# A post-norm decoder layer in float32 on one core: cross queries projected beside the first output projection, with laid-out inputs and a new order of cross attention

## The diff under test

- The cross queries leave the attention loop. A new function replaces the first output projection: per tile of 128 tokens it makes the output projection and the norm, transposes the result, projects the four groups of queries, sums their squares for the norms, transposes them, and stores high part, low part and norms in DRAM. Its weights, those of the query projection now among them, come through two staging slots of 512 KB.
- Cross-attention loads queries and norms by sequence and group (Q in the order). The context and the experts' weights are handed over with their axes turned, so their transposes on TensorE go. The context's high and low parts (cx) are made by ScalarE and GpSimd straight from the loaded tile.
- The probabilities have four buffers in place of two, and CROSS_ORDER is rewritten.

```diff
-SPLIT = ("x", "ctx", "qT", "kT", "v")
+WORK = ("x", "q", "qT", "k", "kT", "v")
+SPLIT = ("x", "qT", "kT", "v")
 SUMS = ("sq",)
 
...
 
 CROSS_ORDER = """
-    pT00 pT01 s1 l10 q2 pT02 e10 l11 sqq2 q3 qT2 pv0 e11 qT3 sqq3 o0 s2 l20 ctx0' pT10 ctx1' pT11 e20 l21
-    pT12 ctx2' x0' s3 e21 pv1 k0' o1 pT20 l30 pT21 k1' sqk0' e30 pT22 sqk1' l31 k2' q0' e31 sqk2' pv2 qT0'
-    o2 q1' sqq0' pT30 kT0' pT31 kT2' pT32 sqq1' kT1' s0' qT1' pv3 l00' l01' o3 e00' v0' e01' v2' v1' kT3'
+    kT3 e00 l01 Q0' v0 s1 e01 l10 e10 l11 Q1' v1 pT00 e11 pT01 v2 pT02 s2 cx0' l20 cx1' pv0 o0 l21 Q2' e20 e21 s3 l30
+    pT10 pT11 k0' e30 pT12 pv1 sqk0' l31 Q3' pT20 k1' o1 e31 pT21 k2' sqk1' pT22 pv2 sqk2' o2 pT30 pT31 pT32 kT0' kT1'
+    pv3 kT2' s0' l00' o3
 """
 SELF_ORDER = """
...
+    P_BUFS = GROUPS if cross else 2
...
+            def load_context(j, part):
+                wait(sp, c_ready, C_PARTS * (j - 1) + part + 1)
+                tiles = slice(part * C_TILES, (part + 1) * C_TILES)
+                sp.dma_start(c_raw[:, tiles, :], context[j].rearrange("(t p) s -> p t s", p=P)[:, tiles, :]
+                             ).then_inc(c_in[part], 16)
+
+            def load_queries(j, g):
+                wait(sp, s_free, PER_GROUP * (unit(j - 1, g) + 1))
+                heads, tokens = slice(g * PER_GROUP, (g + 1) * PER_GROUP), bass.ds(j * SEQ, SEQ)
+                for kept, tile in zip(queries, (f32(q_hi[:, g, :]), f32(q_lo[:, g, :]))):
+                    sp.dma_start(tile.rearrange("p (h s) -> p h s", h=PER_GROUP), kept[:, heads, tokens]
+                                 ).then_inc(q_in[g], 16)
+                sp.dma_start(q_norms[0:SEQ, g, :], queries[2][tokens, heads]).then_inc(q_in[g], 16)
+
...
+                        if cross:
+                            pe.wait_ge(work_free, order.upto(WORK, [("kT", g)], j))
+                            pe.wait_ge(q_in[g], 48 * (j + 1))
+                        else:
+                            pe.wait_ge(work_free, order.upto(WORK, [("qT", g), ("kT", g)], j))
                         if not cross:
...
+                    elif kind == "cx":
+                        tiles = slice(index * C_TILES, (index + 1) * C_TILES)
+                        act.wait_ge(c_in[index], 16 * (j + 1))
+                        wait(act, work_full, order.upto(WORK, KV_DONE, j - 1))
+                        act.activation(c_hi[:, tiles, :], c_raw[:, tiles, :], ACT.Copy).then_inc(c_hi_ready, 1)
...
+                    if kind == "cx":
+                        tiles = slice(index * C_TILES, (index + 1) * C_TILES)
+                        pool.wait_ge(c_hi_ready, C_PARTS * j + index + 1)
+                        pool.tensor_tensor(c_lo[:, tiles, :], c_raw[:, tiles, :], f32(c_hi[:, tiles, :]),
+                                           ALU.subtract).then_inc(c_ready, 1)
+                    elif kind == "sq":
...
+            def load_part(k):
+                if k >= W_SLOTS:
+                    sp.wait_ge(w_lo_ready, k - W_SLOTS + 1)
+                sp.dma_start(stage[:, k % W_SLOTS, :, :], parts[k][0]).then_inc(w_in[k % W_SLOTS], 16)
...
+            for kind, k in split_order():
+                if kind == "h":
+                    load_heads(0, k)
+                else:
+                    load_part(k)
+            load_res(0)
+            sp.dma_start(bq[:, :], bias_q.partition_broadcast(P)).then_inc(bias_in, 16)
+            for k in range(O_PARTS, len(parts)):
+                if k - O_PARTS < CHUNKS:
+                    load_heads(1, k - O_PARTS)
+                load_part(k)
+            load_res(1)
...
+            def store_q(n, g):
+                u = n * GROUPS + g
+                sp.wait_ge(qT_ready, u + 1)
+                for k, (kept, source) in enumerate(zip(q_out, (qT_hi, qT_lo))):
+                    sp.dma_start(kept[:, g * PER_GROUP:(g + 1) * PER_GROUP, n * P:(n + 1) * P], f32(source[:, u % 2, :, :])
+                                 ).then_inc(q_stored[u % 2], 16)
...
+            for n in range(TILES):
+                store(n)
+                if n > 0:
+                    split_q(n - 1, GROUPS - 1)
+                split_x(n)
+                for g in range(GROUPS):
+                    square_q(n, g)
+                    if g >= 1:
+                        split_q(n, g - 1)
+                    if n + 2 < TILES:
+                        split_heads(n + 2, g)
+            split_q(TILES - 1, GROUPS - 1)
...
+            def project(n, first, last):
+                for h in range(first, last):
+                    c = h // CHUNK
+                    if n == 0:
+                        pe.wait_ge(w_lo_ready, h // W_PART + 1)
+                    if h % CHUNK == 0:
+                        pe.wait_ge(lo_ready, CHUNKS * n + c + 1)
+                    if h == 0:
+                        wait(pe, summed, n - 1)
+                    product = three_products(
+                        pe, acc[n % 2][:, :], (h_hi[:, c, h % CHUNK, :], h_lo[:, c, h % CHUNK, :]),
+                        (w_hi[:, h, :], w_lo[:, h, :]), h == 0, h == HEADS - 1)
+                if last == HEADS:
+                    product.then_inc(acc_full, 1)
+
+            def turn_tile(n):
+                pe.wait_ge(normed_ready, n + 1)
+                wait(pe, x_ready, n)
+                for m in range(MODEL_TILES):
+                    last = pe.transpose(turn[:, m * P:(m + 1) * P], normed[:, n % 2, m * P:(m + 1) * P],
+                                        consts.ident[:, :])
+                last.then_inc(turn_full, 1)
+
+            def query(n, g):
+                u = n * GROUPS + g
+                if n == 0:
+                    pe.wait_ge(w_lo_ready, O_PARTS + Q_PARTS * (g + 1))
+                pe.wait_ge(x_ready, n + 1)
+                wait(pe, q_ready, u - 1)
+                for m in range(MODEL_TILES):
+                    last = three_products(pe, q_ps[u % 2][:, :], (x_hi[:, m, :], x_lo[:, m, :]),
+                                          (wq_hi[:, g, m, :], wq_lo[:, g, m, :]), m == 0, m == MODEL_TILES - 1)
+                last.then_inc(q_full, 1)
+
+            def turn_q(n, g):
+                u = n * GROUPS + g
+                pe.wait_ge(q_ready, u + 1)
+                wait(pe, qT_ready, u - 1)
+                for h in range(PER_GROUP):
+                    last = pe.transpose(qT_ps[u % 2][:, h * P:(h + 1) * P], q_tok[:, u % 2, h * P:(h + 1) * P],
+                                        consts.ident[:, :])
+                last.then_inc(q_turned, 1)
+
+            def project_next(n, c):
+                if n + 1 < TILES:
+                    project(n + 1, c * CHUNK, (c + 1) * CHUNK)
+
+            project(0, 0, HEADS)
+            for n in range(TILES):
+                project_next(n, 0)
+                if n > 0:
+                    turn_q(n - 1, GROUPS - 1)
+                project_next(n, 1)
+                turn_tile(n)
+                project_next(n, 2)
+                query(n, 0)
+                project_next(n, 3)
+                for g in range(1, GROUPS):
+                    query(n, g)
+                    turn_q(n, g - 1)
+            turn_q(TILES - 1, GROUPS - 1)
 
...
-            for n, b, j in tiles(dve):
-                if not isinstance(n, int) or n > 0:
-                    dve.wait_ge(hi_ready, n + 1)
-                    dve.tensor_tensor(h_lo[:, b, :, :], h_raw[:, b, :, :], f32(h_hi[:, b, :, :]),
-                                      ALU.subtract).then_inc(lo_ready, 1)
-                    finish(n - 1, 1 - b, j if b else j - 1)
-            finish(TILES - 1, 0, PAIRS)
+            def split_x(n):
+                dve.wait_ge(x_hi_ready, n + 1)
+                dve.tensor_tensor(x_lo[:, :, :], turn[:, :].rearrange("p (m s) -> p m s", m=MODEL_TILES),
+                                  f32(x_hi[:, :, :]), ALU.subtract).then_inc(x_ready, 1)
+
+            def keep_q(n, g):
+                u = n * GROUPS + g
+                dve.wait_ge(q_full, u + 1)
+                if u >= 2:
+                    dve.wait_ge(sums_ready, u - 1)
+                    dve.wait_ge(q_turned, u - 1)
+                dve.tensor_tensor(q_tok[:, u % 2, :], q_ps[u % 2][:, :], bq[:, g * GW:(g + 1) * GW],
+                                  ALU.add).then_inc(q_ready, 1)
+
+            def split_q(n, g):
+                u = n * GROUPS + g
+                dve.wait_ge(qT_hi_ready, u + 1)
+                dve.tensor_tensor(qT_lo[:, u % 2, :, :],
+                                  qT_ps[u % 2][:, :].rearrange("p (h s) -> p h s", h=PER_GROUP),
+                                  f32(qT_hi[:, u % 2, :, :]), ALU.subtract).then_inc(qT_ready, 1)
+
...
+            for n in range(TILES):
+                if n > 0:
+                    split_q(n - 1, GROUPS - 1)
+                split_x(n)
+                for g in range(GROUPS):
+                    keep_q(n, g)
+                    if g >= 1:
+                        split_q(n, g - 1)
+                    if n + 1 < TILES and g == 0:
```

(163 more changed lines are left out.)

308 lines of the change are left out of this document (156 added, 152 removed).

## What the kernel has to compute

```python
x = _layernorm(x + _L0_attn_ref(x, Wq, Wk, Wv, Wo))
x = _layernorm(x + _L0_xattn_ref(x, ctx_2048, mask, Wq, bq, Wk, bk, Wv, bv, Wo, qn_w, kn_w))
x = _layernorm(x + _L0_ffn_ref(x, w_gate_router, w_gate_proj, w_up_proj, w_down_proj))

# cross-attention
q = (hidden_states @ Wq + bq).reshape(b, s, 16, 128).transpose(0, 2, 1, 3)
k = (encoder_hidden_states @ Wk + bk).reshape(b, se, 4, 128).transpose(0, 2, 1, 3)
v = (encoder_hidden_states @ Wv + bv).reshape(b, se, 4, 128).transpose(0, 2, 1, 3)
q, k = _rmsnorm(q, qn_w), _rmsnorm(k, kn_w)          # over the 128 of a head
scores = einsum('bhsd,bhed->bhse', q, k) / sqrt(128) + attention_mask
out = einsum('bhse,bhed->bhsd', softmax(scores), v)  # k, v repeated 4 times
return out.transpose(0, 2, 1, 3).reshape(b, s, 2048) @ Wo
```

## The kernel as it stood

| | |
|---|---|
| time, median of 3 runs | 3671.04 us (3670.96 to 3671.67) |
| the profiled execution | 3670.52 us, span 3668.8 us |
| TensorE matmuls busy | 3409.0 us, 93% of the span |
| TensorE weight loads busy (beside the matmuls) | 2818.9 us, 77% |
| VectorE / ScalarE / GpSimd busy | 1940.2 / 1950.0 / 1651.1 us |
| granted TensorE clock, mean | 0.97 |

### Its profile

One profiled execution on the slowest core, in us unless ns is written; L12 is line 12 of the kernel. 1 busy time (PEld: TensorE's weight loads), 2 busy tenths in 40 slices (PEclk: granted clock), 3 DMA queues, 4 the chain that ended last, 5 costly groups with the idle time before them and its releaser, 6 DMA issues. The chain is left out here.

```text
span 3668.8 us, 67308 instructions
## 1 busy us (share of the span) xinstructions
PE 3409.0 (93%) x19203; PEld 2818.9 (77%) x19203; DVE 1940.2 (53%) x3575; ACT 1950.0 (53%) x7141; POOL 1651.1 (45%) x2063
## 2 busy tenths in 40 slices
PE   8999999999899699999999999999999889978990
PEld 6777777777688588888888888888888768857880
DVE  4333333333443466666666666666666644435446
ACT  6666666666211366656665666566656521214442
POOL 3555555455000155555555555555555525442441
PEclk9999999999899899999999999999999989989995
DMA  3111111111554311101110111011101054435337
GB/s 96 34 38 38 36 37 37 38 34 34 179 151 141 117 38 37 36 26 37 35 36 26 38 34 36 26 38 34 36 26 38 16 172 125 122 91 161 123 120 297
DMA packets 333952, 258.13 MB, mean 70 GB/s; under 512 B 150425, under 2 KB 275584, under 8 KB 333742
## 3 DMA queue, kind: packets, MB, share of 16 engines
q1 hardware_dynamic: 315886, 214.02, 20.1%
q0 software_dynamic: 10784, 29.95, 2.5%
q10 hardware_dynamic: 7200, 13.11, 1.0%
HBM read 169.87 MB, written 87.16 MB: 70 GB/s over the span
## 5 line engine op out<-in xcount | busy, mean ns | idle before, releaser
L689 POOL TENSOR_TENSOR cross_inv_sum<-cross_row_sum,neg_one 100x2 f32<-100x2 f32 x256 | 178.2, 696 | 533.1 <-ACT cross_p L555 533.1
L555 ACT ACTIVATE cross_p<-cross_p,cross_neg_max 100x361 f32<-100x361 f32 x512 | 300.9, 591 | 127.0 <-DVE cross_neg_max L651 127.0
L692 POOL TENSOR_TENSOR cross_p<-cross_p,cross_inv_sum 100x722 f32<-100x722 f32 x256 | 356.1, 1391 | 20.0
L569 ACT ACTIVATE cross_pT_hi<-cross_turn 128x400 fp32r<-128x400 f32 (+1 forms) x384 | 185.6, 502 | 253.1 <-PE cross_turn L470 252.6
L53 PE MATMUL cross_work<-cross_w_hi,cross_c_hi 128*128 128x512 f32 (+1 forms) x768 | 309.7, 403 | 11.0 <-DVE cross_v_lo L621 7.2
L53 PE MATMUL self_work<-self_w_hi,self_x_hi 128*100 128x512 f32 x768 | 312.3, 407 | 8.1 <-ACT self_w_hi L518 6.0
L55 PE MATMUL self_work<-self_w_hi,self_x_lo 128*100 128x512 f32 x768 | 304.7, 397 | 0.0
L54 PE MATMUL self_work<-self_w_lo,self_x_hi 128*100 128x512 f32 x768 | 304.4, 396 | 0.0
L55 PE MATMUL cross_work<-cross_w_hi,cross_c_lo 128*128 128x512 f32 (+1 forms) x768 | 303.9, 396 | 0.0
L54 PE MATMUL cross_work<-cross_w_lo,cross_c_hi 128*128 128x512 f32 (+1 forms) x768 | 303.2, 395 | 0.0
L647 DVE SCALAR_TENSOR_TENSOR cross_p<-cross_scores,cross_norms,cross_mask 100x361 f32<-100x361 f32 x512 | 278.0, 585 | 0.0
(11 more groups left out here) (268 smaller groups left out, 10077.3 us busy)
## 6 DMA issues: line engine op xcount, KB each, us to landing
heads<-self_o SPq DMA_DIRECT2D x128, 200.0 KB, 2.4
heads<-cross_o SPq DMA_DIRECT2D x128, 200.0 KB, 2.5
self_out_h_raw<-heads SPq DMA_DIRECT2D x24, 1024.0 KB, 6.2
cross_out_h_raw<-heads SPq DMA_DIRECT2D x24, 1024.0 KB, 6.4
cross_c_raw<-in_ctx SPq DMA_DIRECT2D x64, 256.0 KB, 3.2
experts_picked<-answers SPq DMA_DIRECT2D x25, 512.0 KB, 7.8
cross_c_raw<-in_ctx SPq DMA_DIRECT2D x32, 210.0 KB, 2.8
self_x_raw<-in_x SPq DMA_DIRECT2D x32, 200.0 KB
```

The costliest lines, as they stand in the source:

```text
L555: last = act.activation(p_sb[0:SEQ, g % 2, h, :], p_sb[0:SEQ, g % 2, h, :], ACT.Exp, bias=neg_max[0:SEQ, g % 2, h:h + 1], accum_out=row_su ...
L569: act.activation(pT_hi[0:kn, g % NBUF, t, :], turn[t % 2][0:kn, 0:PER_GROUP * SEQ], ACT.Copy).then_inc(pT_hi_ready, 1)
L689: pool.tensor_tensor(inv_sum[0:SEQ, g % 2, here], row_sum[0:SEQ, g % 2, here], neg_one[0:SEQ, 0:len(heads)], ALU.pow).then_inc(inv_ready, 1)
L692: pool.tensor_tensor(p_sb[0:SEQ, g % 2, here, :], p_sb[0:SEQ, g % 2, here, :], inv_sum[0:SEQ, g % 2, here].unsqueeze(2).to_broadcast([SEQ, ...
```

## Timing with the edit

Faster: a run takes 1.8% less time than it did.

The changed kernel took 3606.0 us (median of 4 runs, 3600.1 to 3608.4) against 3671.0 us before: a ratio of 0.982, with a 95% interval of 0.981 to 0.984. The profiled execution is 70.6 us shorter than the one before (3668.8 to 3598.2 us of span); it is the fastest of the four.

A forecast was written before the change was run, and what follows sets the result against it. TensorE was taken to bound the kernel where the change acts. 446 us saved, less 327 us added and 20 us of waiting, plus 10 us from the experts, won 109 us; less 64 us idle, 45 us: 3626 us, range 3565 to 3690.

The forecast's parts named there:

- Size of TensorE's work: Cross attention loses 446 us of TensorE work (349 query matmuls, 97 transposes); first output projection gains 327 us (272 and 55).
- Bound by TensorE: Steady cross attention: TensorE busy 1477.70 of 1500 us; first output projection: 261.98 of 280 us, its added work showing in full.
- Waits between dependent steps: Cross attention, query filler gone: 2 us of idle TensorE per batch, 64 us in all.
- The chain it named: Late in cross attention's order: last key tile squared (four times 303 ns), normalised (1006 ns), scaled (1041 ns) before its transposes.
- Start of the query stage: First output projection: 4 MB of query weights through two small slots, covered only by second tile's projection; 20 us of waiting.
- The experts: Experts' stage: starts without transposes, load of weights stays; 10 us less.
- The way to the other side: Cross attention: scores, exponentials, scaling, transposes set the batch, 43 us instead of 40; 96 us more, about 3720 us; slower 0.22.

## Looking back

### Why the prediction was right, and where it was not

The main cause of the measured gain (3671.0 to 3606.0 us) is TensorE work that the change does away with, in an order that keeps TensorE supplied. TensorE's busy time fell by 118.8 us, and only 48.2 us of that came back as idle time in a span 70.6 us shorter. With 336 query matmuls put back, as many as tiles of 128 tokens save over tiles of 100, the kernel took 3682.9 us; with the context transposes put back it took 3647.4 us. The other half of the cause is the order: the context transposes alone, taken out of the kernel before in its old order, left it at 3665.2 us, and with everything as changed but the order of before, less the steps that are gone, the kernel took 3991.7 us. Whether the new order needs its four probability buffers was not tried.

- **Size of TensorE's work, right.** The prediction let cross attention lose 446 us of TensorE work (queries, and transposes of x, context and queries) and the first output projection gain 327 us. The stages' busy times moved by -432.4 and +336.2 us, and the 336 matmuls put back cost 76.8 us where 336 x 0.227 = 76 us were reckoned.
- **"Bound by TensorE", right only with the new order.** The prediction took all TensorE work removed from cross attention as time saved, less one charge for waits. It read that from a busy share of 98.5% in steady cross attention (96% over the whole stage). With the context transposes alone taken out of the kernel before, TensorE was still busy for 95% of the stage, but it took 1720 us in place of 1721: 24.4 us less busy, 23.4 us more idle. In the new order the same transposes, put ahead of the key projections, cost 41.4 us. The Trainium skill, in "Perfetto Trace Analysis", section "Identifying the Most-Contended Engine", says that the busy share of matmuls is not a good measure of how close a kernel is to roofline, as pipelined instructions look smaller in the trace. The runs show something narrower: a share of 95 to 96% stood for a stage that gained next to nothing from less work (old order) and for one that gained all of it (new order).
- **Waits between dependent steps, mis-sized.** The prediction charged 2 us of new idle time per sequence, 64 us, for the loss of the queries as filler. The chain it named is there: squares, norm and scaling of the last key tile take until 5.0 us after its projection. But transposes, a weighted-value product and the last group's transposes fill most of that time, and no wait in the list of steady cross attention is for the scaling. The output eviction, which the prediction placed behind the squares, does hold TensorE for 0.5 us a sequence, yet it starts only when the weighted values have ended, with the squares done 0.2 us earlier. All named waits rose from 0.8 to 0.9 us per sequence, all idle time from 0.8 to 1.1 us: about 0.3 us in place of 2. Over the whole of cross attention, with its start and end, idle time even fell by 2.6 us; the stage is 435 us shorter, not 446 - 64 = 382.
- **How near the sum came is partly luck.** Cross attention was 53 us better than forecast, the query stage 18 us worse (365 us longer, not 327 + 20 = 347) and the experts, with the load of their weights, 14 us worse. With 5 us won ahead of these stages the profiled execution is 26 us better than forecast; by the medians 3606.0 us stand against 3626 us, 20 us.
- **Start of the query stage, nearly right.** 20 us of waiting were estimated for 4 MB of query weights through two small slots. In the first 67 us of the stage TensorE was idle for 22.4 us, in the first 63 us before the change for 1.3 us. The longest of these waits, 10.6 us, is for the second tile's heads, whose split stands behind splits of query weights on VectorE; 7.3 us are for the output weights, which now come through the same slots. Over the whole stage, whose end holds the wait for cross attention's first weights, idle time rose by 28.8 us.
- **The experts, wrong.** 10 us were to be saved by loading weights that need no transposes; no row was given for that size. The stretch grew by 2 us: from the first load to the first token tile it took 43.2 us before and 44.5 us after, so the loads and splits set it (the first token tile waits for the last split), and the 23.5 us less of TensorE work turned into 25.5 us of idle time.
- **The way to the other side did not come, but is real.** It was that without the filler the chain of scores, exponentials, scaling and transposes sets a sequence, at 43 us. With the new order a sequence takes 39.13 us. With the old one waits of that kind do set it: cross attention took 1673 us, at 51 us a sequence, only 48 us less than before the change, while the queries had added 365 us to the stage ahead. TensorE then waited 107.8 of 900 us for the division of probabilities on GpSimd, where it stands in one queue with the norms of the keys, and 28.1 us for the scaled keys.

### What to carry to other kernels

Before work is taken from the engine that reads busiest, look at what stands between its dependent steps: work that fills a wait can be free, and taking it away may buy next to nothing until the order is made anew. Here 12 transposes a sequence were worth 6 us where they filled waits in the old order, and 41 us ahead of the key projections in the new one. When a large piece leaves an interleaved loop, rewrite the order in the same change and read the list of waits and not the busy share. A transpose that runs while the engine waits for loads anyway, as those of the experts' weights, may not be worth taking away; that is read from the length of the stretch, and no run changed it alone.

### What the runs showed of the hardware

With the cross order of before put into the changed kernel, the mean granted clock of TensorE in cross attention was 0.89; it was 0.99 in the kernels before and after. Its two levels are 1.2 and 2.4 GHz, and the mean lies between them because it falls for a part of each sequence. From 2225.0 to 2230.0 us TensorE was busy for only 1.1 us, as it waited 3.37 us for a division of probabilities and then, from 2229.45 us, 1.55 us for scaled keys. From 2230.0 to 2235.0 us the granted clock was 0.50, the lower level, and the score matmuls of that stretch start 0.30 us apart. TensorE was busy without a break from 2231.0 us on, and from 2237.5 us the clock was 1.00 again; by 2236 us score matmuls start 0.17 us apart. The mean duration of a score matmul from 1700 to 2600 us shows it too, first with the old order, then with the new:

```profile
L53 PE MATMUL cross_scores<-cross_k_hi,cross_q_hi 128*100 128x362 f32 x277 | 110.9, 400 | 0.0
```

```profile
L53 PE MATMUL cross_scores<-cross_k_hi,cross_q_hi 128*100 128x362 f32 x366 | 122.7, 335 | 0.0
```

So the old order is paid for twice: 264 us of more idle time and 122.6 us of longer busy time make up the 387 us by which the stage is longer than in the new order. How much of the 122.6 us is the clock, and how much the fresh start after each wait, was not separated.
